# A transformer layer on eight cores: two stack sets, a ring of feed-forward chunks, two load queues, a new order and identity products in TensorE's gaps

**Profiler page.** One profiled execution on the slowest core, in us unless ns is written; L12 is line 12 of the kernel. 1 busy time (PEld: TensorE's weight loads), 2 busy tenths in 40 slices (PEclk: granted clock), 3 DMA queues, 4 the chain that ended last, 5 costly groups with the idle time before them and its releaser, 6 DMA issues.

```text
span 280.6 us, 4694 instructions; the slowest of 8 cores (271.2 to 280.6 us)
## 1 busy us (share of the span) xinstructions
PE 211.4 (75%) x1693; PEld 169.3 (60%) x1693; DVE 147.4 (53%) x346; ACT 130.7 (47%) x249; POOL 88.6 (32%) x90
## 2 busy tenths in 40 slices
PE   7379301839857695991777989899797897897995
PEld 2279101537556583561645859787474897786995
DVE  7269030965218972333894627996266358124160
ACT  2334363037820137431462596665749741784140
POOL 8984158131301330000311134521005364117400
PEclk9759755558986888555775799999999798999799
DMA  6945898100440004043000065002300012100011
GB/s 143 286 165 119 235 291 193 31 5 2 111 123 0 0 7 110 2 134 102 2 5 5 18 187 142 7 5 65 91 8 6 2 52 60 44 0 2 0 40 37
DMA packets 16390, 19.91 MB, mean 71 GB/s; under 512 B 1920, under 2 KB 14416, under 8 KB 16080
## 3 DMA queue, kind: packets, MB, share of 16 engines
q1 hardware_dynamic: 16368, 19.61, 25.1%
HBM read 7.57 MB, written 1.05 MB: 31 GB/s over the span
## 4 chain that ended last, share of the span: by engine, by line
PE 46%; DVE 12%; issue 12%; SPq 10%; DMA 9%; POOL 5%; ACT 5%; DVEq 0%; ACTq 0%; POOLq 0%
PE bank L1061 20%; SPq L414 8%; PE bank L1274 6%; PE bank L1225 5%; DMA stage<-in_w 5%; PE bank L1189 3%; PE bank L1176 2%; PE bank L1234 2%; DVE mx_A L904 2%; DMA q_st_B<-rot_c_c 2%; PE bank L1106 2%; PE bank L1043 2%; PE bank L1161 2%; DVE xr L956 2%; ACT probs L695 2%
## 5 line engine op out<-in xcount | busy, mean ns | idle before, releaser
L695 ACT ACTIVATE probs<-bank 128x512 f32<-128x512 f32 (+1 forms) x96 | 49.3, 614 | 13.9 <-PE bank L1189 11.2
L904 DVE TENSOR_REDUCE mx_A<-bank 128x2 f32<-128x512 f32 x64 | 39.6, 681 | 13.9 <-PE bank L1161 13.9
L1161 PE MATMUL bank<-k_st_a,q_st_A 64*128 64x256 f32 x128 | 17.4, 383 | 20.5 <-DMA q_st_A<-rot_c_q 12.8
L1161 PEld LDWEIGHTS bank<-k_st_a,q_st_A 64*128 64x128 f32 x128 | 12.2, 242 | 26.3 <-DMA q_st_A<-rot_c_q 13.2
L913 DVE TENSOR_REDUCE mx_B<-bank 128x4 f32<-128x308 f32 x32 | 13.7, 474 | 24.9 <-PE bank L1176 24.9
L1225 PE MATMUL bank<-probs,v_a 128*32 128x256 f32 x256 | 19.7, 431 | 2.6 <-ACT probs L695 2.6
L580 POOL TENSOR_TENSOR h_lo<-h_f,h_hi 128x512 fp32r<-128x512 f32 x12 | 15.5, 1297 | 18.2 <-DVE h_hi L967 18.2
L533 POOL TENSOR_TENSOR w_lo<-stage,w_hi 128x512 fp32r<-128x512 f32 (+1 forms) x8 | 16.7, 2086 | 13.0 <-ACT w_hi L616 13.0
L721 ACT ACTIVATE h_f<-bank,small_t 128x256 f32<-128x256 f32 x32 | 13.3, 470 | 16.0 <-PE bank L1061 15.2
L1274 PE MATMUL bank<-w_hi,h_hi 128*128 128x256 f32 x64 | 20.3, 318 | 0.0
L1061 PE MATMUL bank<-t_hi_C,w_hi 128*128 128x256 f32 x64 | 19.2, 300 | 0.5 <-POOL t_lo_C L558 0.5
(11 more groups left out here) (163 smaller groups left out, 561.9 us busy)
## 6 DMA issues: line engine op xcount, KB each, us to landing
k_st_a<-rot_h_k SPq DMA_DIRECT2D x16, 128.0 KB
stage<-in_w SPq DMA_DIRECT2D x2, 1024.0 KB, 12.1
q_st_A<-rot_h_q SPq DMA_DIRECT2D x16, 128.0 KB
q_st_B<-rot_h_c SPq DMA_DIRECT2D x16, 128.0 KB
lnw_s<-in_lnw SPq DMA_DIRECT2D x3, 512.0 KB, 8.4
xr<-in_x SPq DMA_DIRECT2D x4, 256.0 KB, 8.6
k_st_a<-rot_c_k SPq DMA_DIRECT2D x8, 128.0 KB
q_st_A<-rot_c_q SPq DMA_DIRECT2D x8, 128.0 KB
```

The lines of the kernel that those rows point to most:

```text
L695: s_.activation(probs[0:rows, PROBS[f"{s}{k}"][bt], :], bank(f"{s}shift{k}", bt)[0:rows, :], ACT.Exp, scale=SCALE).then_inc(p_done[s].sem, 1)
L904: v.reduce_max(mx["A"][:, t, par, pair:pair + 2], bank(f"Ascore{k}", bt).rearrange("p (a n) -> p a n", a=2), AX.X).then_inc(mx_done["A"].s ...
L1161: last = mm(o[par][:, j * L:(j + 1) * L], q_st["A"][r, 2 * c + j, t * P:(t + 1) * P], k_st_a[r, 2 * c + j, :], start=True, stop=True)
```

**Old kernel.**

| | before |
|---|---|
| device time, median of 3 runs | 280.78 us (279.4 to 282.49) |
| device time of the profiled execution | 282.36 us |
| span of its slowest core (core 4) | 280.6 us |
| spans of the other cores | 271.2 to 279.9 us |
| mean granted TensorE clock, by core | 0.807 to 0.850 |
| busy: TensorE, VectorE, ScalarE, GpSimd | 211.4, 147.4, 130.7, 88.6 us |
| DMA traffic | 19.91 MB, mean 71 GB/s; HBM read 7.57 MB |

**Reference program.**

```python
# per batch element: x 256x256, context 77x256, cond 256; 16 heads of 16
xn = _adaln(x, noise_emb, ln1_w, ln1_b)          # layer norm, gain and offset from cond
q, k, v = jnp.split(xn @ qkv_w.T, 3, axis=-1)    # q and k rotated (_rope)
x = x + _attn(q, k, v) @ sa_out_w.T              # stage A, self-attention
xn = _adaln(x, noise_emb, ln2_w, ln2_b)
q = _rope((xn @ q_w.T).reshape(B, L, N_HEADS, HEAD_DIM))
k = _rope((context @ k_w.T).reshape(B, L_ctx, N_HEADS, HEAD_DIM))
x = x + _attn(q, k, context @ v_w.T) @ ca_out_w.T    # stage B, cross-attention
xn = _adaln(x, noise_emb, ln3_w, ln3_b)
h = jax.nn.gelu(xn @ ffn_w1.T + ffn_b1, approximate=False)
x = x + (h @ ffn_w2.T + ffn_b2)                  # stage C, feed-forward, 1024 hidden
```

**Modification.** Self-attention gets two sets of stacks, used by elements in turn (`q_st_A0`, `q_st_A1`, `k_st_A0`, `k_st_A1`). The feed-forward's hidden chunks go through a ring of three chunk pairs, with the remainder written in the place of the full value, and the second product takes a pair for both row tiles before the next pair; its output lies in two banks, and each half is added and stored by itself. The remainders of the normalised values are in place too. The loads are split between the queues of SyncE and ScalarE. The stacking of the first element's queries and keys stands ahead of the context's. Some normalisations go to VectorE. The orders of all engines and the bank assignment are new. 23 groups of 1 to 16 identity products (143 products, each 128x128 in float32, whose results nobody reads) stand at fixed places of TensorE's order.

```diff
...
-NSLOT = 8
+NSLOT = 6
+NRING = 3
...
+    "A0": (0, 2, 2, 0),
+    "A1": (1, 3, 3, 1),
+    "A2": (2, 0, 0, 4),
...
+        def overlaid(name, low_name, shape):
+
+            with nc.sbuf_tensor(name, shape, f32) as full:
+                pass
+            return full, sb(low_name, shape, f32r)
...
-        h_f = sb("h_f", [P, 2, 2 * L])
-        h_hi, h_lo = sb("h_hi", [P, NF, L], f32r), sb("h_lo", [P, NF, L], f32r)
+        t_hi, t_f, t_lo = {"C": sb("t_hi_C", [P, NC, L], f32r)}, {}, {}
+        t_f["C"], t_lo["C"] = overlaid("t_f_C", "t_lo_C", [P, NC, L])
+        h_f, h_lo = overlaid("h_f", "h_lo", [P, NRING, 2, L])
...
-        q_st = {s: sb(f"q_st_{s}", [P, NPAIR, L], f32r) for s in "AB"}
-        k_st_a = sb("k_st_a", [P, NPAIR, L], f32r)
+        q_st |= {f"A{k}": sb(f"q_st_A{k}", [P, NPAIR, L], f32r) for k in range(2)}
+        k_st = [sb(f"k_st_A{k}", [P, NPAIR, L], f32r) for k in range(2)]
...
+        def ring(bt, k):
+            return (NF // 2 * bt + k) % NRING
...
+            def ones_rows(k):
+                sp.wait_ge(ones_source_ready, 1)
+                sp.wait_ge(zeroed["kB" if k == 2 else f"kA{k}"], NPAIR // 2 if k == 2 else 1)
+                one = o_n[:].rearrange("p t n -> p (t n)")
+                if k < 2:
+                    sp.dma_start(k_st[k][0:P:VW, :, :].bitcast(f32),
+                                 one[0:P:VW, None, 0:L].to_broadcast([P // VW, NPAIR, L])).then_inc(ones_ready[k], 16)
+                else:
+                    for par in range(2):
+                        rows = slice(SROW * par, SROW * (par + 1), VW)
+                        sp.dma_start(k_st_b[rows, :, par, :].bitcast(f32),
+                                     one[rows, None, 0:LCA].to_broadcast([SROW // VW, NPAIR, LCA]))\
+                            .then_inc(ones_ready[k], 16)
...
             def clear_rows(bt, s):
-                if bt == 0:
-                    sp.wait_ge(zeroed["kA"], 1)
-                    sp.wait_ge(zeroed["q" + s], 1)
+                if s == "A":
+                    if bt < 2:
+                        sp.wait_ge(zeroed[f"kA{bt}"], 1)
+                        sp.wait_ge(zeroed[f"qA{bt}"], 1)
+                    else:
+                        sp.wait_ge(*shifted["A"].at(bt - 2))
+                    sp.dma_start(q_st[f"A{bt % 2}"][0:P:VW, :, :].bitcast(f32),
+                                 k_st[bt % 2][1:P:VW, :, :].bitcast(f32)).then_inc(cleared[bt % 2], 16)
                 else:
-                    sp.wait_ge(*shifted[s].at(bt - 1))
-                sp.dma_start(q_st[s][0:P:VW, :, :].bitcast(f32),
-                             k_st_a[1:P:VW, :, :].bitcast(f32)).then_inc(stacked[s].sem, 16)
+                    if bt == 0:
+                        sp.wait_ge(zeroed["kA0"], 1)
+                        sp.wait_ge(zeroed["qB"], 1)
+                    else:
+                        sp.wait_ge(*shifted["B"].at(bt - 1))
+                    sp.dma_start(q_st["B"][0:P:VW, :, :].bitcast(f32),
+                                 k_st[0][1:P:VW, :, :].bitcast(f32)).then_inc(stacked["B"].sem, 16)
...
-            load_input(0); load_small(); load_weight("q"); load_weight("k"); load_norm_weight(0); load_rope()
-            load_weight("v"); load_context(); load_weight("ck"); load_input(1); load_weight("cv")
-            load_norm_weight(1); load_weight("sa"); load_weight("cq"); clear_rows(0, "A"); clear_rows(0, "B")
-            ones_rows(); stack_keys_high(0); stack_keys_low(0); load_norm_weight(2); load_weight("ca")
...
+            def store(bt, t):
+                sp.wait_ge(*res_done["C"].at(bt, t + 1))
+                sp.dma_start(out_d[bt, :, t], xr[:, bt, t]).then_inc(out_stored.sem, 16)
...
+            load_input(0); load_small(); load_weight("q"); load_weight("k"); load_weight("v"); load_input(1)
+            load_context(); load_weight("ck"); load_weight("cv"); load_weight("sa"); load_weight("cq")
+            clear_rows(0, "A"); ones_rows(0); clear_rows(1, "A"); ones_rows(1); ones_rows(2)
+            stack_queries_high(0, "A", "q"); stack_queries_low(0, "A", "q"); stack_keys_high(0); stack_keys_low(0)
+            stack_context_keys(0); stack_context_keys(1); stack_queries_high(1, "A", "q")
+            stack_queries_low(1, "A", "q"); max_rows(0, "A"); stack_keys_high(1); stack_keys_low(1)
+            clear_rows(0, "B"); clear_rows(2, "A"); max_rows(1, "A"); stack_queries_high(2, "A", "q")
+            stack_keys_high(2); stack_queries_low(2, "A", "q"); stack_keys_low(2); clear_rows(3, "A")
...
+            def zero_cross_queries():
+                pool.wait_ge(*v_ready["B"].at(B - 1))
+                pool.wait_ge(kx_proj, 2)
+                pool.wait_ge(ctx_lo, 1)
+                g.memset(q_st["B"][:].bitcast(f32), 0.0).then_inc(zeroed["qB"], 1)
...
+            zero_queries(1); zero_keys(0); ones_source(); identity(); identity_rounded(); power(0, "A")
...
+                before = NF // 2 * bt + k - NRING
+                if before >= 0:
+                    bt_, k_ = before // (NF // 2), before % (NF // 2)
+                    act.wait_ge(*(proj_out["C"].at(bt_) if k_ == NF // 2 - 1 else f2.at(bt_, k_ + 1)))
...
+            load_norm_weight(0); load_rope(); load_norm_weight(1); load_norm_weight(2); load_input(2)
+            load_weight("ca"); load_weight("w1"); load_bias(); load_weight("w2"); load_input(3)
+            norm_product_copy(0); weight_high("q"); modulate(0, "A"); weight_high("k"); weight_high("v")
+            context_high(); weight_high("ck"); normalise(1, "A"); rotated_high(0, "q"); values_self(0)
+            modulate(1, "A"); rotated_high(0, "k"); weight_high("cq"); norm_product_copy(1); weight_high("sa")
+            weight_high("cv"); norm_product_copy(2); weight_high("ca"); context_keys_high(); weight_high("w1")
+            normalise(2, "A"); values_cross(0); rotated_high(1, "q"); weight_high("w2"); values_cross(1)
...
+            def normalise(bt, s):
+                dve.wait_ge(*nmr_done[s].at(bt))
+                if XN_USE[s][bt]:
+                    dve.wait_ge(*ln_t[XN_USE[s][bt][0]].at(XN_USE[s][bt][1]))
+                for t in range(NT):
+                    v.tensor_scalar(xn[:, t, :], xr[:, bt, t, :], mv[s][:, t, 0:1], rstd[s][:, t:t + 1],
+                                    ALU.subtract, ALU.mult).then_inc(xn_done[s].sem, 1)
...
+            def keep_warm(k, n):
+                if k == 0:
+                    pe.wait_ge(ident_ready, 1)
+                o = fill(f"Gwarm{k}", 0)
+                for _ in range(n):
+                    last = mm(o[:, 0:P], ident[:], ident[:], start=True, stop=True)
+                last.then_inc(kept_warm.sem, 1)
 
...
+            def feed_forward_out(bt, k):
+                o = [fill(f"Fout{t}", bt) if k == 0 else bank(f"Fout{t}", bt) for t in range(NT)]
+                pe.wait_ge(*hlo_done.at(bt, k + 1))
+                weights("w2", bt)
+                (wh, wl), r = w_["w2"], ring(bt, k)
+                for t in range(NT):
+                    for j in range(2):
+                        ts = slice(t * P, (t + 1) * P)
+                        hh, hl = h_hi[:, r, j, ts], h_lo[:, r, j, ts]
+                        for n, (h_, w__) in enumerate(((hh, wh), (hl, wh), (hh, wl))):
+                            last = mm(o[t][:, 0:D], h_, w__[:, 2 * k + j, :], start=(k == 0 and j == 0 and n == 0),
+                                      stop=(k == NF // 2 - 1 and j == 1 and n == 2))
+                    if k == NF // 2 - 1:
+                        last.then_inc(proj_out["C"].sem, 1)
+                if k < NF // 2 - 1:
+                    last.then_inc(f2.sem, 1)
+
+            norm_transpose(0, "A"); keep_warm(0, 3); norm_product(0); keep_warm(1, 5); norm_product_turn(0)
+            keep_warm(2, 16); project(0, "q"); project(0, "k"); project_values(0); norm_transpose(1, "A")
+            keep_warm(3, 2); norm_product(1); project_context_keys(0); project_context_keys(1)
+            norm_product_turn(1); keep_warm(4, 4); norm_product(2); keep_warm(5, 7); project(1, "q")
+            norm_product_turn(2); keep_warm(6, 15)
+            for k in range(4):
+                scores_self(0, k)
+            project_context_values(0); norm_transpose(2, "A"); scores_self(0, 4); project_context_values(1)
+            scores_self(0, 5); project_context_values(2); scores_self(0, 6); scores_self(0, 7)
+            project_context_values(3); project(1, "k"); keep_warm(7, 8); max_transpose(0, "A"); keep_warm(8, 16)
+            shifted_self(0, 0); shifted_self(0, 1); shifted_self(0, 2); keep_warm(9, 4); shifted_self(0, 3)
+            keep_warm(10, 4); weighted(0, "A", 0); shifted_self(0, 4); keep_warm(11, 1); scores_self(1, 0)
+            weighted(0, "A", 1); scores_self(1, 1); shifted_self(0, 5); norm_transpose(3, "A"); scores_self(1, 2)
+            shifted_self(0, 6); weighted(0, "A", 2); shifted_self(0, 7); scores_self(1, 3); keep_warm(12, 7)
```

(210 more changed lines are left out.)

567 lines of the change are left out of this document (197 added, 370 removed), and 3 rows, old and new, of the table XN_USE.

**After the run.** New time over old: 0.893, so faster.

The changed kernel takes 250.75 us (median of 4 runs, 250.43 to 251.11) against 281.63 us for the kernel before: a ratio of 0.893, 95% interval 0.886 to 0.899. The profiled execution took 250.43 us, and its slowest core's span is 248.4 us.

The account below looks back on a forecast made before the run. TensorE was taken to set the pace where its inputs are there, but often to starve before the last 31 us. The sum was 280.8 - 10 - 14 - 4 - 6 + 5 = 251.8, say 252 us, range 236 to 267.

Parts of the forecast that it names:

- The term for the sets, 14 us: Self-attention: a second stack set lets the next element's stacking overlap the attention before; 14 of 22 us counted.
- The start, 10 us: Kernel start: two load queues and early first stacks let the first self-attention scores begin some 12 us sooner; 10 us counted.
- The slower case that the prediction named: Second-queue bulk loads still delay stacks, cold identity products hold TensorE's path 20 us or more; near 286 us, slower 0.04.
- The clock, 6 us: TensorE's cold stretches: identity products bring the clock nearer full, gaining perhaps 6 us.
- the products in the way of ready work, 5 us: TensorE's in-order path: identity products standing ahead of ready work cost about 5 us.
- The estimate of the products' own time: TensorE: 143 identity products at 0.27 us each, the transposes' shape, take 39 us, mostly inside idle time.
- The late part, 4 us: Late part of the kernel: the new order and the ring smooth it by perhaps 4 us.

**Why the total came out right, and its terms did not.**

The kernel was forecast at 252 us and took 250.75, 11% less than before. The direction, the place (the self-attention stages and their single stack) and the total were right. The forecast was a sum of five terms: 10 us for an earlier start, 14 for the second stack set, 4 for the late part and 6 for a higher clock were taken off, and 5 were added for identity products in the way of ready work. The first was too large and the second too small, and it was luck that their errors cancelled. The third stays open. The last two were seen only together, and their sum was near nil as forecast.

**The main cause.** It is the second set of stacks for self-attention's queries and keys together with the order that it allows: the next element's scores are computed among the shifted scores, the second pass of scores, of the element before. With the changed kernel's other parts kept, one set and the scores moved as late as it forces took 292.7 us (1.036 of the kernel before); two sets with the scores as late took 270.28 us (0.966); two sets with the scores early took 249.08 to 250.75 us (0.887 to 0.893). By the ratios, stacking early is worth (1.036 - 0.966) x 281 = 20 us and placing the next element's scores among the shifted scores of the one before is worth (0.966 - 0.887) x 281 = 22 us, which only the second set permits. VectorE takes 64 maxima of 0.68 us for self-attention, and gets none while the scores are held back: in the new order it waited 52.6 us for them with one set and 11.3 us with two. Its first and last self-attention maximum started at 48.7 and 188.8 us before, and at 49.6 and 145.8 us after; with one set in the new order the last started at 190.3 us.

The two prices add up to 42 us and the change gave 31, since they count from the one-set version of the new order, which is 10 us slower than the kernel before. They also hold for VectorE's and ScalarE's orders as the changed kernel has them. What a second set would give in the old order, in which VectorE waited only 13.9 us for these scores, was not run.

**The term for the sets, 14 us, was too small.** It said that a second set lets the next element's stacking overlap the attention before it. It was read from two runs of stacking DMAs on the chain of waits, 11 us each, with part of it taken off. That prices the transfer, not the work behind it. The second element's first maxima started at 86.4 us before and at 71.8 after, so at that transition alone 14.6 us were won; the third element's started 34.8 us sooner than before and the fourth's 42.7.

**The start, 10 us, gave nothing.** The prediction saw TensorE wait 12.8 us for the first stacked queries, and expected their scores some 12 us sooner with the loads on two queues and the first stacks issued early. That wait did go, and the first scores began at 43.7 us instead of 47.9. But the first self-attention maximum started at 49.6 us against 48.7, as new waits took its place. The first layer norm moved from ScalarE, which took 1.08 us for it at 8.85 us, to VectorE, which took 6.9 us from 10.6 us, while GpSimd cleared buffers; TensorE waited 11.5 us for it. It started late as well: the first input's load took 7.35 us with two load queues and 3.51 us with one. With all loads back in one queue the kernel took 247.34 us (0.867 of the kernel before, against 0.887 and 0.893 for the changed kernel), so the second queue wasn't a gain but cost some 2%. The 4.2 us that the first scores had won were lost on VectorE: a small addition on two inputs, 0.42 us elsewhere, took 4.7 us from 45.0 us on, while GpSimd was busy, and the first maximum stood behind it. The slower case that the prediction named, loads of the second queue in the way of the stacks, came true for the first input and not for the stacks, whose last transfer took 2.8 us. The Trainium skill, DMA: Bandwidth & Descriptors, section Issuing engines are not separate DMA queues, says that transfers run on the same 16 engines whoever starts them, and that several issuers save only the time to issue. The two runs agree: the first input came later (7.35 us against 3.51) where a second issuer's transfers ran beside it.

**The clock, 6 us, and the products in the way of ready work, 5 us, together gave nothing.** The prediction had 143 identity products fill TensorE's gaps, so that its clock is nearer full, and stand in the way now and then. The net of 1 us was near the truth, but neither part is seen by itself: taking the products out takes away both. Without the 143 products the kernel took 248.02 us (0.879, interval 0.871 to 0.886) at a mean clock of 0.87 to 0.90 by core, against 249.08 (0.887, interval 0.879 to 0.894) with them at 0.95 to 0.97. Adding 139 such products to the kernel before raised its clock from between 0.79 and 0.85 to between 0.88 and 0.96, by core, and left its time as it was (ratio 1.0005, interval 0.995 to 1.006). The tempting reading is that the kernel is faster because TensorE's clock rose from 0.81 to 0.96: its busy time without the products fell from 211.4 to 180.8 us, nearly as much as the span. It is wrong, since without the products the real work kept TensorE busy for 194.5 us and the kernel was no slower. Without products the clock was 0.54 from 60 to 75 us, and ScalarE did as much there as at full clock (8.45 us busy against 8.54). Where real products are dense, from 75 us on, it rose by itself to 0.93 and 1.00. The Trainium skill, TensorE: Matmul & The Clock Gate, section What's actually happening, puts it so: "the default state is throttled, and activity releases the throttle." The trace agrees (0.54 where TensorE was busy for 9.9 of 15 us, 1.00 where for 22.2 of 25), and the runs add that filler products which raised the clock gave no time in either order.

**The estimate of the products' own time held, in part by luck:** 143 at 0.27 us were put at 39 us, and they were busy for 38.4. The 0.27 us were read from one record of a transpose of the same shape. But transposes overlap: 32 of them kept TensorE busy for 5.6 us, 0.18 each. An identity product left two such records, and with their overlap took 0.27 us.

**The late part, 4 us, stays open.** The prediction expected 4 us from the ring of feed-forward chunk pairs and the new order; neither was undone alone. From the last self-attention maximum to the end there were 280.6 - 188.8 = 92 us before and 248.4 - 145.8 = 103 us after; with late scores or one set in the new order it was 104 and 100. So of the 43 us that self-attention was done sooner, 11 were given back behind it. That doesn't show a loss there, since the new order leaves more of the other stages for the end, and no run separates it.

**What to carry to other kernels.**

When one buffer holds the next item back, price the second buffer by how much sooner the engine behind it gets its first work, not by the transfer that the chain of waits shows; then move the work that needs the buffer forward, as about half of the gain (22 of 42 us) lay in that here. A low TensorE clock in a stretch full of waits is a symptom: take the filler products out, or put them into the old kernel, before they are given credit. A wait that goes away is a gain only if nothing else is due at the same moment; here 12.8 us went, and 11.5 and 5.5 us of others came.

**What was not expected of the hardware.**

A small VectorE operation stood still while GpSimd wrote. In the changed kernel, min/median/max in ns:

```profile
L913 DVE TENSOR_SCALAR xn<-xr,mv_A,rstd_A x2: 395/3490/6586, 10.6 to 17.1; 128x256 f32<-128x256 f32 x2
L913 DVE TENSOR_SCALAR xn<-xr,mv_B,rstd_B x2: 408/410/412, 96.5 to 96.8; 128x256 f32<-128x256 f32 x2
```

On another core (core 0) of the same execution:

```profile
L913 DVE TENSOR_SCALAR xn<-xr,mv_A,rstd_A x2: 1300/1778/2256, 10.3 to 12.5; 128x256 f32<-128x256 f32 x2
```

GpSimd in that time on the slowest core, by start and length:

```profile
10.50 4.37 POOL L583 MEMSET k_st_b<- 128x1248 f32 x4
...
15.24 1.80 POOL L579 MEMSET k_st_A<- 128x2048 f32 x1
```

The same operation mostly takes 0.41 us elsewhere and took 6.59 us from 10.6 us on, ending when GpSimd's last memset of the row did (15.24 + 1.80 = 17.04 us), across a dozen GpSimd instructions. Two of the eight cores show this; on the other six the two operations took 1.30 and 2.26 us beside the same memsets. With all loads in one queue three cores had the 6.59 us, on the slowest core 3.7 us earlier, right behind the same GpSimd step. A second case is at 45.0 us, where a two-input operation on 128x256 took 4.7 us instead of 0.4 beside 5.92 us of GpSimd subtractions, right ahead of the first maximum:

```profile
44.97 4.71 DVE L934 TENSOR_TENSOR rot_c_q<-rot_c_q,rot_s 128x256 f32<-128x256 f32 x1
```

```profile
43.47 5.92 POOL L608 TENSOR_TENSOR w_lo<-stage,w_hi 128x512 fp32r<-128x512 f32 x2
```

Each of the eight cores has one of 3.9 to 4.8 us there. With one queue, three cores had none of more than 0.5 us there, and their first maximum started at 43.3 to 45.0 us. The Trainium skill, SBUF — State Buffer, section Who interferes with whom, has VectorE and GpSimd share one pair of ports as an exclusive lock, and names `tensor_scalar` among the operations that can need it, in their two-port modes. The second case fits that. For the first it is not shown that the operation ran in such a mode: undisturbed it took 0.41 us, as long as a two-input operation of its shape. Only the coincidence in time speaks for it: no run here moved the memsets away, so the cause is argued, not shown.
